# Dropped blocks fetched by rows and summed on ScalarE, the adjacency block as the stationary operand, more blocks in split precision

**Trace summary.** The page is one execution under the profiler, slowest core; times in us unless marked ns, Lnnn a source line. Parts: engine busy times, 40 slices in busy tenths (PEclk is TensorE's granted clock), DMA queues, the critical chain, the costliest instruction groups (busy, mean ns, idle before and its releaser), DMA issues.

```text
span 1050.7 us, 8741 instructions
## 1 busy us (share of the span) xinstructions
PE 874.4 (83%) x2712; PEld 500.0 (48%) x2712; DVE 876.2 (83%) x520; ACT 351.9 (33%) x698; POOL 166.4 (16%) x152
## 2 busy tenths in 40 slices
PE   0024257697999999999999999999969999989996
PEld 0002023243444444445454545454548777767784
DVE  5989988988889996897979797968349998899885
ACT  3021021120220202231313323111147677667773
POOL 2010021110211201121112111100120212251110
PEclk9976698799999999999999999999989999999998
DMA  9999999999999997998899988878558999999990
GB/s 358 422 422 420 422 421 420 418 383 395 422 419 423 420 421 262 346 361 342 320 375 313 359 315 334 312 298 279 217 200 327 356 355 355 346 333 365 368 367 11
DMA packets 53757, 367.71 MB, mean 350 GB/s; under 512 B 6208, under 2 KB 6336, under 8 KB 10448
## 3 DMA queue, kind: packets, MB, share of 16 engines
q1 hardware_dynamic: 51120, 358.70, 87.7%
q0 software_dynamic: 2592, 8.46, 2.3%
HBM read 362.94 MB, written 4.19 MB: 349 GB/s over the span
## 4 chain that ended last, share of the span: by engine, by line
PE 70%; DMA 14%; DVE 8%; POOL 2%; ACT 2%; issue 2%; SPq 1%; DVEq 0%; ACTq 0%; POOLq 0%
PE h_ps L493 45%; DMA block_sb<-adj 9%; PE h_ps L503 8%; PE h_ps L500 7%; PE h_ps L501 7%; DMA guest_sb<-adj 5%; DVE acc_sb L433 4%; DVE alo_sb L401 4%; POOL dinv_sb L657 2%; PE y_ps L520 1%; PE rows_ps L470 1%; ACT g_sb L615 1%; SPq L370 1%; ACT y_sb L577 0%; ACT ahi_sb L600 0%
## 5 line engine op out<-in xcount | busy, mean ns | idle before, releaser
L493 PE MATMUL h_ps<-block_sb,g_sb 128*128 128x512 f32 x1096 | 488.4, 605 | 44.6 <-DMA block_sb<-adj 33.8
L433 DVE TENSOR_TENSOR acc_sb<-acc_sb,block_sb 128x2048 f32<-128x2048 f32 x185 | 424.0, 2292 | 40.4 <-DMA block_sb<-adj 26.4
L493 PEld LDWEIGHTS h_ps<-block_sb,g_sb 128*128 128x128 f32 x1096 | 211.0, 194 | 312.2 <-issue 276.5
L401 DVE TENSOR_TENSOR alo_sb<-block_sb,ahi_sb 128x1024 fp32r<-128x1024 f32 x204 | 270.4, 1352 | 68.7 <-ACT ahi_sb L600 65.2
L600 ACT ACTIVATE ahi_sb<-block_sb 128x1024 fp32r<-128x1024 f32 x204 | 214.0, 1061 | 246.3 <-PE h_ps L503 162.8
L503 PE MATMUL h_ps<-alo_sb,ghi_late_sb 128*128 128x512 f32 x328 | 133.8, 408 | 14.7 <-DVE alo_sb L401 14.6
L500 PE MATMUL h_ps<-ahi_sb,ghi_late_sb 128*128 128x512 f32 x328 | 131.5, 401 | 8.7 <-DVE glo_late_sb L395 6.5
L501 PE MATMUL h_ps<-ahi_sb,glo_late_sb 128*128 128x512 f32 x328 | 129.9, 396 | 0.0
L657 POOL TENSOR_TENSOR dinv_sb<-rows_sb,power_sb 128x4 f32<-128x4 f32 x16 | 30.1, 1882 | 477.1 <-ACT rows_sb L611 477.1
L433 DVE TENSOR_TENSOR acc_sb<-acc_sb,guest_sb 128x2048 f32<-128x2048 f32 x39 | 89.4, 2292 | 12.5 <-DMA guest_sb<-adj 10.9
L470 PE MATMUL rows_ps<-ones_sb,fold_sb 128*128 128x1 f32 x128 | 17.2, 255 | 83.0 <-DVE fold_sb L443 83.0
(11 more groups left out here) (44 smaller groups left out, 468.2 us busy)
## 6 DMA issues: line engine op xcount, KB each, us to landing
block_sb<-adj SPq DMA_DIRECT2D x293, 1024.0 KB, 7.4
guest_sb<-adj SPq DMA_DIRECT2D x45, 1024.0 KB, 17.3
g_sb<-x SPq DMA_DIRECT2D x16, 256.0 KB, 9.0
xres_sb<-x POOLq DMA_DIRECT2D x16, 256.0 KB, 5.3
out<-y_sb POOLq DMA_DIRECT2D x16, 256.0 KB, 5.3
bias_sb<-b POOLq DMA_DIRECT2D x1, 64.0 KB, 7.2
wT_sb<-wT SPq DMA_DIRECT2D x1, 64.0 KB, 8.6
```

Of the source, the lines that this page charges most:

```text
L401: nc.vector.tensor_tensor(alo_sb[:, k % SPLITS], slot_ap(slot_of[n])[:, half * HALF:(half + 1) * HALF], ahi_sb[:, k % SPLITS], ALU.subtrac ...
L433: nc.vector.tensor_tensor(acc_sb[:], before, flat, ALU.add).then_inc(sums_done, 1)
L493: mm = nc.tensor.matmul(bank[:], g_sb[:, j, a], slot_ap(slot_of[n])[:, a], start=start, stop=stop)
```

**Timings so far.**

- median of 3 runs: 1052.27 us (1050.5 to 1053.03)
- profiled execution: span 1050.7 us
- TensorE matmul (PE): 874.4 us busy, 83%
- VectorE (DVE): 876.2 us, 83%
- ScalarE (ACT): 351.9 us, 33%
- DMA: 362.94 MB read, 4.19 MB written
- chain that ended last: PE 70%, DMA 14%, DVE 8%

**Reference program.**

```python
h = jnp.maximum(_layernorm(x, axis=-1), 0.0)          # x: 8192 x 128
A_hat = adj + jnp.eye(n)                              # adj: 8192 x 8192, float32
d_inv_sqrt = A_hat.sum(axis=1) ** (-0.5)
A_norm = d_inv_sqrt[:, None] * A_hat * d_inv_sqrt[None, :]
return x + (A_norm @ h) @ W.T + b                     # W: 128 x 128
```

**Modification.**

- Each dropped upper block is no longer loaded as a transposed block in the first pass: the dropped part of a strip comes in its natural row order, in pieces of up to 2048 columns for 128 rows, and ScalarE sums each piece along its rows.
- The bands are other ones: 39 upper blocks are kept, 97 dropped and fetched again (353 blocks' worth of loads).
- The scaled features already carry W (z), with a 129th column of ones. In 109 blocks the float32 product has 128 x 128 of the block stationary and the 129 columns of z moving, 16 products a block; for lower blocks the column of ones gives the row sums, so VectorE does not add them.
- 147 blocks go in digits: the 97 fetched again, 11 kept and 39 lower ones (VectorE still adds these 50 for the row sums). Each block is split whole, not in halves; the low digit overwrites the block.
- Totals live in SBUF: VectorE adds each strip's PSUM result there. Digit results are turned by TensorE. At the end GpSimd scales the total and adds residual and bias, ScalarE scales the digit part, and VectorE adds the two.
- A planner in the program orders each engine's work.

```diff
-BANDS = [5, 4, 4, 4, 4, 3, 3, 2, 2, 2, 1, 1, 1, 1, 1, 1]
...
-def reach(i, n_strips):
-
-    return min(i + BANDS[i], n_strips - 1)
-
...
+BANDS = [4, 5, 3, 2, 3, 0, 1, 4, 0, 1, 0, 0, 0, 0, 0, 0]
+LOWER_DIGITS = [0, 0, 0, 0, 0, 0, 0, 0, 0, 3, 3, 5, 6, 7, 7, 8]
+KEPT_DIGITS_FROM = 9
+DIGITS_FROM = 5
+DIRECT_FROM = 12
...
+STAGE_END = 6
+DIGIT_ENDS = [15, 13, 11, 9, 7, 5]
+SLOTS = 16
+STAGE_AT = SLOTS - STAGES - len(DIGIT_ENDS)
+SLOT_ENDS = [ALWAYS] * STAGE_AT + [STAGE_END] * STAGES + DIGIT_ENDS
+GUESTS = [(12, 11), (8, 7), (4, 3)]
+LATE_GUESTS = [0, 4, 8, 12]
...
+def chunks(s, n):
+    first, d = (reach(s, n) + 1) * STRIP, n - 1 - reach(s, n)
+    count = -(-d // CHUNK)
+    width = STRIP * d // count // P * P if count else 0
+    return [(first + h * width, width if h < count - 1 else n * STRIP - first - h * width) for h in range(count)]
...
+    for s in range(n):
+        kept = [("block", s, j, False) for j in range(s, reach(s, n) + 1)]
+        sums = [("rows", s, a, h) for a in range(TILES) for h in range(len(chunks(s, n)))]
+        upper = kept + sums if KEPT_FIRST else sums + kept
+        lower = [("block", s, j, False) for j in range(s) if (s, j) not in taken]
+        early = [("block", i, j, False) for i, columns in ahead.get(s, []) for j in columns]
+        other = early + lower if AHEAD_FIRST else lower + early
+        u = l = 0
+        for at in range(len(upper) + len(other)):
+            if at == X_AT and s + 1 < n:
+                order.append(("x", s + 1, 0, 0))
+            if l < len(other) and (u == len(upper) or l * len(upper) <= u * len(other) * MIX):
+                order.append(other[l])
+                l += 1
+            else:
+                order.append(upper[u])
+                u += 1
+    for i in list(range(DIRECT_FROM, n)) + list(range(DIRECT_FROM)):
+        order += [("block", i, j, True) for j in range(reach(i, n) + 1, n)]
+    return order
...
+            digits = [c for c in range(DIGITS_FROM, i - 1) if (i, c) not in taken][:LOWER_DIGITS[i]]
+            if again or (j >= KEPT_DIGITS_FROM if j >= i else j in digits):
+                self.kind[k] = "spl"
+                group = i if not again or i >= DIRECT_FROM else n + i
+                self.members.setdefault(group, []).append(k)
+            else:
+                self.kind[k] = "stat"
+            if not again and (j >= i or j in digits):
+                self.summed[i].append(k)
+            elif not again and (i, j) not in taken:
+                self.own[i].append(k)
+        self.groups = sorted(self.members)
+        last = {g % n if g >= n else g: g for g in self.groups}
...
+        z_sb = sb("z_sb", [P, NS, TILES, WIDE])
+        total_sb = sb("total_sb", [P, NS, TILES, WIDE])
...
+        def stat_tile(pair, c, width=WIDE, at=0):
+            start = c % 2 * (WIDE + 1) + at
+            return main_ps[:, 2 * pair + c // 2, start:start + width]
...
+            def add_own(s):
+                dve.wait_ge(rows_summed, s + 1)
+                if s == 0:
+                    dve.wait_ge(totals_zeroed, NS // 4)
+                wait_total(dve, s, "own", s)
+                first = 0 if own_order[s] else D
+                nc.vector.tensor_tensor(total(s, first, WIDE), total(s, first, WIDE), stat_whole(0, first, WIDE),
+                                        ALU.add).then_inc(own_added, 1)
+            def add_early(q):
+                _, i, blocks, kept = early[q]
+                dve.wait_ge(stats_done, stat_place[blocks[-1]])
+                wait_total(dve, i, "early", q)
+                end = D if kept else WIDE
+                nc.vector.tensor_tensor(total(i, 0, end), total(i, 0, end), stat_whole(1 + q % SETS, 0, end),
+                                        ALU.add).then_inc(early_added, 1)
...
+            def total_rows(s):
+                dve.wait_ge(own_added, s + 1)
+                rest = pieces_sb[:, s, :, 0]
+                if s in rest_value:
+                    dve.wait_ge(rest_ready, rest_value[s])
+                    rest = rest_sb[:, s]
+                nc.vector.tensor_tensor(rows_sb[:, s], total_sb[:, s, :, D], rest, ALU.add).then_inc(rows_ready, 1)
...
+            def block_low(n):
+                k = split_place[n] - 1
+                if n in sum_place:
+                    dve.wait_ge(sums_done, sum_place[n])
+                dve.wait_ge(high_ready, k + 1)
+                nc.vector.tensor_tensor(low_sb[slot_of[n]][:], slot_ap(slot_of[n]), high_sb[k % STAGES][:],
+                                        ALU.subtract).then_inc(low_ready, 1)
...
+            def add_part(g):
+                i = plan.strip_of(g)
+                dve.wait_ge(products_turned, turn_place[g])
+                wait_total(dve, i, "add", g)
+                nc.vector.tensor_tensor(total_sb[:, i, :, 0:D], total_sb[:, i, :, 0:D], turn_ps[:],
+                                        ALU.add).then_inc(parts_added, 1)
...
+            def project(s):
+                pe.wait_ge(hT_ready, s + 1)
+                for a in range(TILES):
+                    mm = nc.tensor.matmul(z_ps[:, a], hT_sb[:, a * P:(a + 1) * P], wT_sb[:], start=True, stop=True)
+                mm.then_inc(projected, 1)
...
+            def stat(n):
...
                 for a in range(TILES):
+                    for c in range(TILES):
+                        mm = nc.tensor.matmul(stat_tile(pair, c), tile[:, a, c * P:(c + 1) * P], z_sb[:, j, a],
+                                              start=first and a == 0 and c % 2 == 0, stop=a == TILES - 1,
+                                              skip_group_check=True)
+                mm.then_inc(stats_done, 1)
...
+            def row_sums(s):
+                pe.wait_ge(folded, s + 1)
+                if not own_order[s] and s >= 1:
+                    pe.wait_ge(own_added, s)
+                for c in range(TILES):
+                    mm = nc.tensor.matmul(stat_tile(0, c, 1, D), fold_sb[:, c * P:(c + 1) * P], ones_sb[:, 0:1],
+                                          start=not own_order[s] and c % 2 == 0, stop=True, skip_group_check=True)
+                mm.then_inc(rows_summed, 1)
...
+            def split_product(n):
+                j, g, k = loads[n][2], plan.group_of[n], split_place[n] - 1
+                first, last = group_order[g][0] == n, group_order[g][-1] == n
+                bank, high, low = main_ps[:, bank_of[g]], high_sb[k % STAGES], low_sb[slot_of[n]]
...
+                pe.wait_ge(zlo_ready, zlo_place[j])
+                pe.wait_ge(high_ready, k + 1)
+                for a in range(TILES):
+                    nc.tensor.matmul(bank, zhi_sb[j][:, a], high[:, a],
+                                     start=first and a == 0, stop=False, skip_group_check=True)
+                    nc.tensor.matmul(bank, zlo_sb[j][:, a], high[:, a],
+                                     start=False, stop=False, skip_group_check=True)
+                pe.wait_ge(low_ready, k + 1)
+                for a in range(TILES):
+                    mm = nc.tensor.matmul(bank, zhi_sb[j][:, a], low[:, a],
+                                          start=False, stop=last and a == TILES - 1, skip_group_check=True)
+                mm.then_inc(splits_done, 1)
...
+            def turn_product(g):
+                pe.wait_ge(products_taken, take_place[g])
+                if turn_place[g] >= 2:
+                    wait_turned_used(pe, plan.turned[turn_place[g] - 2])
+                for c in range(TILES):
+                    mm = nc.tensor.transpose(turn_ps[:, c], taken_sb[:, take_place[g] % 2, c * P:(c + 1) * P],
+                                             ident_sb[:])
+                mm.then_inc(products_turned, 1)
...
+            def sum_rows(n):
+                _, s, a, h = loads[n]
+                act.wait_ge(block_loaded[slot_of[n]], 16 * fill[n])
+                piece = slot_ap(slot_of[n]).rearrange("p a i -> p (a i)")[:, 0:chunks(s, NS)[h][1]]
+                nc.scalar.activation(piece, piece, ACT.Copy,
+                                     accum_out=pieces_sb[:, s, a, h:h + 1]).then_inc(pieces_done, 1)
...
+            def scale_z(s):
+                for k, (first, _) in enumerate(GUESTS):
+                    if s == first:
+                        wait_slot_left(act, SLOTS + k)
+                act.wait_ge(projected, s + 1)
+                act.wait_ge(dinv_ready, s + 1)
+                nc.scalar.activation(z_sb[:, s, :, D], ones_sb[:], ACT.Copy)
+                for a in range(TILES):
+                    ins = nc.scalar.activation(z_sb[:, s, a, 0:D], z_ps[:, a], ACT.Copy, scale=dinv_sb[:, s, a:a + 1])
+                ins.then_inc(z_ready, 1)
...
+            def block_high(n):
...
+                nc.scalar.activation(high_sb[k % STAGES][:], slot_ap(slot_of[n]), ACT.Copy).then_inc(high_ready, 1)
...
+            def take(g):
+                act.wait_ge(splits_done, max(split_place[n] for n in group_order[g]))
+                if take_place[g] > 2:
```

(154 more changed lines are left out.)

836 lines of the change are left out of this document (558 added, 278 removed).

**Effect.** The kernel now needs 3.0% less time.

The new kernel takes 1019.66 us (median, 1017.81 to 1023.25) where the kernel before takes 1052.29 us: a ratio of 0.9699, 95% interval 0.9671 to 0.9727. The profiled execution spans 1016.0 us, 34.7 us less than before. The queue carries more (HBM read 378.67 MB instead of 362.94), TensorE is busy 861.8 us instead of 874.4, VectorE 601.6 instead of 876.2, ScalarE 618.5 instead of 351.9.

A forecast was written before the change was run, and what follows sets the result against it. The prediction took DMA to bound the kernel early and TensorE later. TensorE's 886 us of work, some 100 us of early idle time and 10 to 15 us at the end gave 1000 us, range 955 to 1050.

The forecast's parts named there:

- TensorE's work: Whole kernel: 109 stationary blocks and 147 digit blocks, 428 + 403 us, with turns, projections and row sums 55 us: 886 us.
- the idle time: TensorE in the first strips, at DMA pace, about 42 us a strip: some 100 us idle; the end adds 10 to 15 us.
- The 421 GB/s: DMA queue rate from 100 to 200 us, used to price loads: 15 more blocks 37 us, all 353 about 880 us.
- the second pass: After the first pass, which ends near 715 us: 97 x 2.74 us plus turns, ending near 1000 us.
- it no longer binds: VectorE, whole kernel: fewer strip additions, about 400 us less, and 45 more splits, 120 us more, so it stops limiting.
- The rival, weight loads that do not hide: Stationary products: weight loads not hidden behind 129 columns, 0.16 us an instruction, 130 us more, about 1130 us; slower, chance 0.11.

**Why the prediction was right, and where it was not.**

**The main cause.** TensorE has 32 us less to do in strips 10 to 15, the stage from strip 9's scale to strip 15's (a strip's scale is computed once its row sums are complete). TensorE fills this stage before (311.1 of 317 us) and after (279.0 of 283). It took 316.1 us and takes 283.0, 33.2 of the 34.7 us by which the profiled executions differ.

The stage has 91 blocks to multiply before, 18 of them in digits (split into a high and a low part, with three products a tile), and 84 after, 45 of them in digits. A float32 block takes 3.35 us in the old kernel and 3.57 in the new one, a digit block 2.73 us. Estimated from these counts and times, seven blocks fewer are 23 us and 27 more in digits 17, less 9 because the float32 block became dearer: 31 us in all. So the stationary block does not make the product itself cheaper. What it brings are row sums that cost VectorE nothing, and VectorE's room pays for the digits.

The blocks that left the stage are multiplied in the second pass, in which the dropped blocks are fetched again. It takes 15 blocks more and only 2.7 us longer, as TensorE idles about 15 us in it instead of 33 and the products with W (17.1 us there before) have moved to the first pass. Over the whole execution TensorE's work falls by 12.6 us and its idle time by 22.

Three parts were taken back. With the 39 lower digit blocks put back to float32 the kernel took 1061.9 us, TensorE busy 36.7 us more. With VectorE adding the lower float32 blocks again it took 1064.8 us, with VectorE adding the dropped blocks again 1049.2 us, and with both of these 1127.4 us. Each of them loses the gain; the first two are 1.0 and 1.3% slower than the old kernel, the last 7%. The other bands, the stationary operand and the planner's orders were not taken back alone, so how the 32 us divide among them is an estimate.

**Why it stops at 33 us.** One of the three products of the lower digit blocks left out, 36 us by their pace, took 18.5 us off TensorE's busy time, and the kernel took 1022.4 us. VectorE's adds of these blocks cut to 64 columns took 67 us off VectorE: 1021.7 us. Both together gave 1019.9 us. None of it is a gain over 1019.7. Cutting the row pieces to an eighth of their bytes, with the one product left out too, gave 924.7 us, 98 us less than with that product left out alone: 81 in the first ten strips and 19 in the other six. So the loads hold the first ten strips (398 GB/s at a share of 0.99). In strips 10 to 15 the queue now moves 371 GB/s at 0.94 instead of 323 at 0.87, and loads and TensorE stand beside each other: less work for TensorE alone shortened nothing, and less to load was not run alone.

**Right: faster, 955 to 1050 us, 1000 us likeliest.** It took 1019.7 us. VectorE was forecast to lose about 280 us of work net (400 off, 120 on) and lost 274.6. The first pass was forecast to end near 715 us, and the last strip's scale came at 717.2 us, but this is in part luck: TensorE's work was taken too long and its early idle time too short.

**Right in direction, off in size: TensorE's work.** The forecast was 886 us, from 0.123 us an instruction for a stationary block (3.9 us a block). The measured pace at full clock is 0.112 us, 3.57 us a block. The 109 blocks fill 414.8 us instead of 428, part of it at a lower clock (granted 0.89 up to strip 9's scale), and TensorE is busy 861.8 us. This error made the forecast too long.

**Too small: the idle time.** About 100 us at the start and 10 to 15 at the end were forecast; TensorE is idle 154 us in all, 134.8 of it before 434 us. The pace of the loads that the forecast named, about 42 us a strip, held: strip 9's scale comes 383 us after strip 0's, 42.6 us a strip. The size of the idle time was not worked out from it. Ten strips at 42 us are 420 us, and TensorE's work in them measured 299, which leaves 121; the rest is mostly strip 0, whose scale came only at 51.3 us. Where the loads set the pace, cheaper products do not end the stage sooner, they become idle time. The 421 GB/s by which the forecast priced all loads is too high as well: in the first ten strips the queue moved 398 GB/s, and 399 in the kernel before.

**Mis-sized: the second pass.** It was to take about 285 us, with 97 blocks at 2.74 us (266 us), the turns and the end; it took 298.8. TensorE is busy 283.6 us in it, since the turns take about 10 us and some 33 products of the first pass (7 us) still come after the last scale. It is idle about 9 us between 700 and 800 and 6 us after 1000; between 800 and 1000 it is busy throughout.

**Held: "it no longer binds", said of VectorE. Not weighed: the order of its work.** That 67 us less of VectorE's work shortened nothing shows that it does not bind in the new kernel. But its share of the span does not tell how much it could take back. When it added the dropped blocks it was busy 78% of the span, and the kernel took 1049.2 us; with those adds cut to 64 columns, VectorE at 60%, it still took 1036.4 us. Some 17 us of the loss are therefore not VectorE's time. They are put down to the order, which no run changed alone: the folds (VectorE's closing additions of a strip, from which the row sums are made) then come only after the strip's last load. TensorE waits 104 us for them in that kernel, where in the new one it waits 14 us for folds and 79 for loads.

**The rival, weight loads that do not hide.** It would have given 1130 us, from 0.16 us an instruction, a price that stood on no row. Over the run the weight loads of the stationary blocks are busy 411.7 us beside 417.8 us of their products. A product of 129 columns takes 0.87 ns a column (0.112 us an instruction), one of 512 columns in the old kernel 0.82 (0.419 us), so little of the weight loads can be left uncovered.

The Trainium skill says in Perfetto Trace Analysis, Identifying the Most-Contended Engine, that matmul busy time is not a good measure of how close TensorE is to its peak. What busy time did not tell here is whether the stage waits for TensorE alone: at 279.0 of 283.0 us busy it looked so, and less work for it shortened nothing. How near TensorE came to its peak, which the page speaks of, no run here measures. The same page, Optimization Strategy, says that the most contended engine can change from one regime of a kernel to the next. This case agrees: the loads hold the first ten strips (398 GB/s, TensorE busy 299 of 434 us), and between 800 and 1000 us TensorE is busy 200 of 200 us.

**What to carry to other kernels.**

Work that one engine gives up is worth only what the next limit leaves: before building on a full engine, take some of its work away and see whether the stage gets shorter, for one that is 98% busy may not be all that the stage waits for. Read gains and losses from stages marked by an event that both kernels have (here a strip's scale), since an average over the run hid that six strips of sixteen got shorter. Count the work of each stage as well: part of what a stage gains may only have moved to another one, where it is paid for or hides. A reduction that other work queues up behind in order had better end before the last load of its stage; splitting it over two engines may buy that even where neither is full.

**What was not expected of the hardware.**

- TensorE's granted clock took back part of what was saved. With one product of the lower digit blocks left out, 122 fewer products ran in strips 10 to 15, 28 us at their pace of 0.228 us, but the engine's busy time there fell by 14.8 us only. The granted clock stood at 0.96 of full speed instead of 0.99 (a mean of stretches at 2.4 and at 1.2 GHz), after the engine had begun to idle 20 us there instead of 4: from 478 to 483 us it was busy 2.3 of 5 us, and from 483 to 488 us the granted clock was 0.66. With the loads cut as well it was granted 0.99 again and was busy 254.4 us.
- Rows of 5 to 8 KB from a second array cost the queue no rate: 398 GB/s up to strip 9's scale with them, 399 without, at shares of 0.99 and 0.98.
